# Projection prologue: the rotated heads' chain spread over three turns, moments and first scores moved ahead

**Profile.** One profiled execution on the slowest core, in us unless ns is written; L12 is line 12 of the kernel. 1 busy time (PEld: TensorE's weight loads), 2 busy tenths in 40 slices (PEclk: granted clock), 3 DMA queues, 4 the chain that ended last, 5 costly groups with the idle time before them and its releaser, 6 DMA issues. The chain is left out here.

```text
span 745.4 us, 15875 instructions
## 1 busy us (share of the span) xinstructions
PE 604.3 (81%) x6060; PEld 244.8 (33%) x6060; DVE 492.0 (66%) x1144; ACT 486.0 (65%) x746; POOL 324.6 (44%) x427
## 2 busy tenths in 40 slices
PE   4787788830478898998998898989998888987997
PEld 3333333310222222323222233222223333334775
DVE  4668776699348598786798976968995333432511
ACT  3576666611266687777887877887887776773342
POOL 2378767743279583564766445766200000000100
PEclk9988687975599999999999999999999999998999
DMA  7022124471000308303124423031135423000011
GB/s 206 1 85 85 43 91 124 139 238 43 3 1 2 86 16 140 99 15 76 41 47 99 107 52 87 1 87 45 42 86 103 96 67 94 23 28 6 29 43 42
DMA packets 30689, 50.70 MB, mean 68 GB/s; under 512 B 2928, under 2 KB 22416, under 8 KB 27536
## 3 DMA queue, kind: packets, MB, share of 16 engines
q1 hardware_dynamic: 30608, 49.63, 26.0%
HBM read 36.47 MB, written 13.11 MB: 67 GB/s over the span
## 5 line engine op out<-in xcount | busy, mean ns | idle before, releaser
L1321 ACT ACTIVATE probs<-ps_s 128x1024 f32<-128x1024 f32 (+3 forms) x352 | 268.4, 816 | 45.9 <-PE ps_s L1192 44.2
L351 DVE MATCH_REPLACE8 index<-best,index 128x256 f32<-128x256 f32 (+7 forms) x256 | 188.2, 743 | 0.0
L348 DVE MAX8 best<-index 128x8 f32<-128x256 f32 (+7 forms) x256 | 180.5, 747 | 11.5 <-DVEq L206 11.4
L1208 PE MATMUL ps_o<-probs,v_op 128*9 128x512 f32 (+3 forms) x1536 | 161.7, 494 | 5.3 <-ACT out_t L1328 4.8
L1188 PE MATMUL ps_s<-hidden_t,identb 64*64 64x512 bf16 (+3 forms) x1408 | 121.9, 344 | 31.0 <-ACT probs L1321 27.3
L268 PE MATMUL dots_ps<-idx 64*128 64x512 f32 (+3 forms) x384 | 94.2, 569 | 36.0 <-ACT relu L279 33.2
L1192 PE MATMUL ps_s<-q_op,k_op 51*64 51x512 bf16 (+3 forms) x1408 | 117.1, 329 | 0.3 <-issue 0.3
L327 POOL TENSOR_TENSOR index<-index,relu 128x512 f32<-128x512 f32 (+3 forms) x108 | 108.5, 1004 | 9.0
L279 ACT ACTIVATE relu<-dots_ps 128x1024 f32<-128x1024 f32 (+3 forms) x96 | 78.0, 813 | 49.5 <-PE dots_ps L268 35.0
L1188 PEld LDWEIGHTS ps_s<-hidden_t,identb 64*64 64x64 bf16 x1408 | 41.0, 106 | 147.8 <-ACT probs L1321 88.2
L324 POOL TENSOR_SCALAR relu<-relu,iw_cur 128x512 f32<-128x512 f32 (+3 forms) x108 | 64.5, 597 | 43.9 <-POOLq L206 43.7
(11 more groups left out here) (106 smaller groups left out, 680.7 us busy)
## 6 DMA issues: line engine op xcount, KB each, us to landing
q_op<-q_parts SPq DMA_DIRECT2D x32, 192.0 KB
k_op<-k_parts SPq DMA_DIRECT2D x32, 192.0 KB
index_rows<-kept SPq DMA_DIRECT2D x6, 768.0 KB, 5.0
q_op<-q_parts SPq DMA_DIRECT2D x32, 128.0 KB
k_op<-k_parts SPq DMA_DIRECT2D x32, 128.0 KB
q_parts<-parts SPq DMA_DIRECT2D x8, 384.0 KB, 2.7
k_parts<-parts SPq DMA_DIRECT2D x8, 384.0 KB, 2.6
idx<-index_rows SPq DMA_DIRECT2D x6, 512.0 KB, 7.5
```

The source lines that it names most:

```text
L348: chain.mark(nc.vector.max(self.best[:, e], scores))
L351: chain.mark(nc.vector.match_replace(scores, self.best[:, e], scores, TAKEN))
L1208: last = nc.tensor.matmul(ps_o[VW * hl:VW * hl + DK + 1, t0 - BANK * g:BANK], v_op[:, b % 2, j, HL * hg + hl, :], probs[:, k % PB, hl, 0:w ...
L1321: nc.scalar.activation(probs[:, k % PB, 2 * p:2 * p + 2, 0:wd], pair_banks[(2 * k + p) % banks][:, :, 0:wd], ACT.Exp, scale=LOGIT_SCALE).t ...
```

**Starting point.**

| | before |
|---|---|
| median of 3 runs | 745.3 us (742.4 to 745.48) |
| the profiled execution | 747.15 us, span 745.4 us |
| TensorE busy, mean granted clock | 604.3 us (81%), 0.926 |
| VectorE / ScalarE / GpSimd busy | 492.0 / 486.0 / 324.6 us |

**Reference program.**

```python
B, S, D = 4, 1024, 128;  N_HEADS, D_K = 16, 8;  IDX_HEADS, IDX_DIM, TOP_K = 4, 64, 64
h = layernorm(x)
Q, K, V = split(h @ qkv_w.T)                      # 16 heads of 8
Q, K = rope(Q), rope(K)
iq, ik, iw = h @ iq_w.T, h @ ik_w.T, h @ iw_w.T   # 4 index heads of 64, one key, 4 weights
dots = einsum('bthd,bsd->bths', iq, ik)
index_scores = sum(relu(dots) * iw[..., None], axis=2)
masked = where(causal, -1e9, index_scores)
top_mask = the 64 largest of each row of masked
attn = softmax(Q K^T / sqrt(8) + where(top_mask, 0, -1e30))
x = x + (attn V) @ wo_w.T
```

**Change tried.** Groups now pass through the prologue's loop in three turns: head products of group m - 1 come at the beginning of turn m on TensorE, rope products follow the same turn, `rot` is made at the end of that turn, and the parts are made in turn m + 1, high and rest at its beginning, middle and low in the middle. ScalarE normalises two groups ahead, and the loops of ScalarE and GpSimd get one turn more. The values' products come after the index queries and their scores. VectorE collects the moments of all groups in the first turn, and groups 3 to 7 get their inverse roots in one set of GpSimd operations. The tables for rope are loaded after all rows of x.

The chunks of batch 0 are no longer laid out by the rounds that need them: their places are in proportion to width + 150 over the first 0.52 of the slots, which puts all 24 in turns 1 to 4 (7, 6, 6 and 5 of them). The rounds go from the fraction 0.11 to 1.05 of the slots instead of 0.05 to 1.25: after the last turn one round stays instead of four. The first 8 chunks of batch 1 (its tiles 0 to 3) move out of attention of batch 0 into the four slots of turn 7, two in each; there they are weighed by GpSimd as in attention. The other 16 chunks of batch 1 are laid out over the first 0.54 of the steps of batch 0, as in later batches.

```diff
-FIRST_END = 1.25
+FIRST_START, FIRST_END = 0.11, 1.05
+FIRST_SCORES = 0.52
@@ plan_first
-    start = windows(0.05, FIRST_END)
+    start = windows(FIRST_START, FIRST_END)
-    for c, aim in enumerate(chunk_times(start, 0.0)):
-        chunks_at[max(1, min(slots - 1, int(aim * slots + 1)))].append(c)
+    costs = [wd + 150 for _, _, wd, _ in CHUNKS]
+    for c in range(NCHUNK):
+        chunks_at[int(FIRST_SCORES * slots * sum(costs[:c]) / sum(costs))].append(c)
@@ chunks_of
-    if b == 0:
-        out = [(1, c) for c in [*FIRST_AT.get(k, []), *CHUNKS_AT[k]]]
-    else:
-        out = [(b + 1, c) for c in BEHIND_AT[k]]
+    out = [(b + 1, c) for c in BEHIND_AT[k]]
+SECOND_AT = {SLOTS * (2 * B - 1 - FIRST) + x: AHEAD[at:at + 2] for x, at in enumerate(range(0, len(AHEAD), 2))}
@@ project_and_select_first, sync
-            load(1)
+            for n in range(1, NA):
+                load(n)
...
-                if m:
+                if m >= 2:
                     for a in (0, 1):
-                        store(m - 1, a)
+                        store(m - 2, a)
@@ vector
             for m in range(NA + 1):
-                if m + 2 < NA:
-                    moments(m + 2)
                 if m == 0:
                     mask_gram()
+                    collect(2)
+                    moments(2)
                     sum_rows()
+                    collect(3)
                     multiply_heads()
+                    for n in range(4, NA):
+                        collect(n)
+                    moments(3)
...
-                fill(m, 0)
-                fill(m, 1)
                 if m:
                     rope(m - 1, 0)
                     rope(m - 1, 1)
-                fill(m, 2)
-                fill(m, 3)
+                for q in range(SLOTS):
+                    fill(m, q)
@@ scalar
-            for m in range(NA + 1):
-                if m + 1 < NA:
-                    normalise(m + 1)
+            normalise(1)
+            for m in range(NA + 2):
+                if m >= 2:
+                    for a in range(2):
+                        high(m - 2, a)
                 if m < NA:
                     keep_index(m, 2)
                     keep_index(m, 3)
-                    values(m, 0)
-                    values(m, 1)
                 fill(m, 0)
...
                 fill(m, 1)
-                if m:
-                    for a in range(2):
-                        high(m - 1, a)
+                if m >= 2:
+                    middle(m - 2, 0)
+                    middle(m - 2, 1)
+                if m < NA:
+                    values(m, 0)
+                    values(m, 1)
                 fill(m, 2)
-                if m:
-                    middle(m - 1, 0)
-                    middle(m - 1, 1)
+                if m + 2 < NA:
+                    normalise(m + 2)
                 fill(m, 3)
@@ gpsimd
+                if m >= 2:
+                    rest_of(m - 2, 0)
+                    rest_of(m - 2, 1)
                 fill(m, 0)
                 fill(m, 1)
-                if m:
+                if m >= 2:
+                    low(m - 2, 0)
+                    low(m - 2, 1)
+                fill(m, 2)
+                if 1 <= m <= NA:
                     rotate(m - 1, 0)
                     rotate(m - 1, 1)
-                    rest_of(m - 1, 0)
-                    rest_of(m - 1, 1)
-                fill(m, 2)
-                if m:
-                    low(m - 1, 0)
-                    low(m - 1, 1)
                 fill(m, 3)
@@ tensor
             for m in range(NA + 1):
+                if m:
+                    head_phase(m - 1)
                 if m < NA:
-                    index_phase(m)
+                    index_queries(m)
                 fill(m, 0)
...
+                fill(m, 1)
+                if m < NA:
+                    value_phase(m)
-                fill(m, 1)
-                if m:
-                    head_phase(m - 1)
                 fill(m, 2)
                 fill(m, 3)
@@ attend_all, gpsimd
-            sel.begin_combine(chain, 1)
             for b in range(B - 1):
                 place_values(b + 1)
-                for c in BEHIND if b else range(NCHUNK):
+                for c in BEHIND:
                     sel.combine(pool, chain, b + 1, c)
```

More of the change, by code:

```diff
@@ L69, in windows @@
     return [first + (last - first) * sum(PAIR_COST[:p]) / COST_SUM for p in range(PAIRS + 1)]
[L72 to L80, removed]
 NTURN = 6
@@ L87 @@
 TURNS = {0: (2, 3), 1: (4, 5)}
-FIRST_AT = {0: range(0, 1), 1: range(1, 3), 2: range(3, EARLY)}
 AHEAD = [c for c, chunk in enumerate(CHUNKS) if chunk[0] < 4]
@@ L105, in plan_batch @@
     start = windows(0.0, 0.955)
[L106 to L109, removed]
     events = {}
@@ L117, in plan_batch @@
         events.setdefault((p, min(ROUNDS, r)), []).append((what, n))
-    return chunks_at, events
+    return events
 SLOTS = 4
@@ L143, in plan_first @@
     return chunks_at, rounds_at
-CHUNKS_AT, EVENTS = plan_batch()
+EVENTS = plan_batch()
 def laid_out(chunks, first, last):
@@ L393, in project_and_select_first @@
         sin = sb("sin", [P, S], F32)
-        power = sb("power", [P, NT], F32)
+        power = sb("power", [P, NA, NT], F32)
         same_head = sb("same_head", [P, P], F32)
@@ L401, in project_and_select_first @@
         xs = rows[:].rearrange("p b (g j) d -> p (b g) j d", g=GROUPS)
[L402 to L406, removed]
+        stats = sb("stats", [P, NA, NT, 6], F32)
+        mv = sb("mv", [P, NA, NT, 2], F32)
+        rstd = sb("rstd", [P, NA, NT], F32)
+        shift = sb("shift", [P, NA, NT], F32)
+        var = sb("var", [P, NA, NT], F32)
         xn = sb("xn", [P, NT, D], F32)
@@ L452, in project_and_select_first @@
         block = ctx.enter_context(nc.Block())
+        NORMED = (range(0, 1), range(1, 2), range(2, 3), range(3, NA))
         NHEAD, NINDEX = 4, 5
@@ L461, in project_and_select_first @@
         BANK_OF = {"iq0": 5, "iq1": 0, "ik": 5}
-        MADE = {"iq0": 1, "iq1": 2, "ik": 5}
+        MADE = {"iq0": 1, "iq1": 2, "ik": 3}
         def slot(m, q):
-            return SLOTS * (m - FIRST) + q if m >= FIRST else None
+            return SLOTS * (m - FIRST) + q if FIRST <= m <= NA else None
         @block.sync
@@ L494, in _ @@
             sp.dma_start(identb[:], t["identb"]).then_inc(s_tab, 16)
-            for n in range(2, NA):
-                load(n)
-            for m in range(NA + 1):
+            for m in range(NA + 2):
                 if m < NA:
                     store_index(m)
-                if m == NA - 1:
+                if m == NA - 2:
                     sp.wait_ge(s_st[1], 16 * 2)
@@ L526, in fill, with collect, moments @@
                         sel.select(dve, picks, 0, p, r)
-            def moments(n):
-                x = xs[:, n]
+            def collect(n):
                 dve.wait_ge(s_x[n], 16)
-                dve.wait_ge(s_var, n)
                 for j in range(NT):
-                    chain.mark(nc.vector.bn_stats(stats[:, j], x[:, j]))
+                    chain.mark(nc.vector.bn_stats(stats[:, n, j], xs[:, n, j]))
+            def moments(group):
                 chain.wait()
[L535 to L539, removed]
+                for n in NORMED[group]:
+                    for j in range(NT):
+                        last = nc.vector.bn_aggr(mv[:, n, j], stats[:, n, j])
                 last.then_inc(s_var, 1)
@@ L591, in _ @@
             nc.vector.memset(q_op[:], 0.0).then_inc(s_init, 1)
+            collect(0)
             moments(0)
+            collect(1)
             moments(1)
             for m in range(NA + 1):
-                if m + 2 < NA:
-                    moments(m + 2)
                 if m == 0:
                     mask_gram()
+                    collect(2)
+                    moments(2)
                     sum_rows()
+                    collect(3)
                     multiply_heads()
+                    for n in range(4, NA):
+                        collect(n)
+                    moments(3)
                 if m == 1:
                     largest_head()
+                    nc.vector.memset(k_op[:], 1.0).then_inc(s_init, 1)
+                    dve.wait_ge(s_tab, 48)
                 if m == 2:
                     bound_row()
-                fill(m, 0)
-                fill(m, 1)
                 if m:
-                    if m == 1:
-                        nc.vector.memset(k_op[:], 1.0).then_inc(s_init, 1)
-                        dve.wait_ge(s_tab, 48)
                     rope(m - 1, 0)
                     rope(m - 1, 1)
-                fill(m, 2)
-                fill(m, 3)
+                for q in range(SLOTS):
+                    fill(m, q)
             for p, r in FIRST_ROUNDS[-1]:
@@ L627, in fill @@
                         sel.keep_positive(act, 0, c)
+                    for c in SECOND_AT.get(slot(m, q), ()):
+                        sel.keep_positive(act, 1, c)
             def normalise(n):
```

(42 more changed lines are left out.)

**After the run.** Change in run time: -3.1%.

The changed kernel takes 722.05 us (718.73 to 723.35) against 745.39 us before: a ratio of 0.969, 95% interval 0.9649 to 0.9731. The profiled execution took 723.35 us, span 721.6 us.

A forecast was written before the change was run, and what follows sets the result against it. The prediction saw no full engine in the prologue, with one group's chain inside one turn making VectorE and ScalarE wait. 745.3 - 10 (earlier attention start) - 8 (batch 0) = 727 us, 8 times in 10 between 713 and 740.

The forecast's parts named there:

- 10 us from an earlier start of attention: Prologue: attention was to start about 10 us earlier, 15 us recovered from VectorE's waits less 5 us for turn 7.
- 8 us from batch 0: Attention of batch 0: 8 us counted from overlapping waits, VectorE's 11.4 us for first scores and relu's 10.9 us for GpSimd's sums.
- the 15 us inside the other term: Prologue: 15 of VectorE's 34.1 us of waits for head products were to come back, net of the late start.
- 5 for the eight chunks in turn 7: Turn 7: GpSimd's sums for eight chunks of batch 1 were to delay the last rope products by some 5 us.
- The step that failed: Prologue, 20 to 160 us: spreading one group's chain over turns was to remove most of VectorE's 34.1 and ScalarE's 35.5 us waits.
- The feared side: Turns 1 to 4 and turn 7 stretch by 25 us in all on crowded chunks, eating both gains: about 752 us.
- the 20 us forecast: Turns 1 to 4, with the 24 chunks pressed in, were to become ScalarE's and last about 20 us each.

**Why the prediction held, and which of its steps did not.**

727 us was forecast and 722.05 us measured. The sum was 10 us from an earlier start of attention and 8 us from batch 0; measured were 7.65 and 16.46 us. The two places of the gain were right. That the total came out within 5 us is in part luck: batch 0 gave twice its term, and the 15 us inside the other term came for the most part from elsewhere than forecast.

**The main cause.** Before the change, 16 of batch 1's 24 score chunks (dots on TensorE, relu on ScalarE, weighting and sums on GpSimd) lay in the first eleven of the 48 steps of attention of batch 0, and between the first and second output copies GpSimd was busy 33.44 of 36 us. TensorE and ScalarE take logits, dots and relu in program order, so attention stood behind those sums. With the eight chunks back in their old places and all else changed, batch 0 took 141.35 us, as before the change (141.86), against 125.40 with the change. With all 24 chunks laid out evenly in batch 0 it took 132.10 us: 9.25 us were crowding, and by subtraction 6.70 us were the work of the eight chunks, which the prologue now does. With 24 operations of GpSimd left out in the crowded places batch 0 fell by 8.0 us, and with even places the same omission changed nothing (132.10 us): for most of the crowding GpSimd set the pace. How it did so is in part open. With the relief TensorE's granted clock in that stretch was 1.00 instead of 0.86, and its 255 matmuls took 24.31 instead of 28.28 us; no run tells this from the waits. By medians, the other parts of the change bring 745 to 746 us to 730.13, and moving the chunks brings that to 722.05; even places, without the move, gave 719.07.

**The mis-sized term.** The prediction counted 8 us in batch 0 from two waits, VectorE's 11.4 us for first scores and relu's 10.9 us for GpSimd's sums. The term measured 16.46 us. The first wait was beside the point: with even places VectorE still waited 9.8 us for scores while the stretch between the copies took 21.2 us instead of 35.5. The second wait pointed at GpSimd, but its length was not the price: with the eight chunks back relu waited only 4.8 us for the sums, and the stretch took 35.3 us all the same. What told more was the busy share of the stretch, GpSimd at 93%. And the sum had no term for the work of the eight chunks that leaves attention, the 6.70 us above.

**The start of attention, 10 us forecast, 7.65 measured.** The 10 us were 15 from the reordered prologue less 5 for the eight chunks in turn 7. Four profiled executions of that prologue without the eight chunks started attention at 173.80, 173.82, 175.67 and 178.14 us, 17.8 to 13.5 us earlier than before the change. The eight chunks cost 183.99 - 178.14 = 5.9 us against the last of them, whose granted clock from 30 to 50 us was that of the changed kernel (0.74), and 8.3 to 10.2 us against the others (1.00). Both parts are near their forecast, as far as single executions tell. The eight chunks act as forecast: VectorE waited 6.46 us for the last head products, and without the eight chunks it did not wait for them. ScalarE's timeline in turn 7 has the last relu but one behind GpSimd's sums:

```profile
154.44 1.02 ACT L261 ACTIVATE relu<-dots_ps 128x1024 f32<-128x1024 f32 x1 [2.73 <-POOL index L309]
```

TensorE's timeline there, and then busy times by stretch, in which the granted clock is the number behind GpSimd's instructions, 0.50 and 0.64:

```profile
151.76 1.13 PE L250 MATMUL dots_ps<-idx 64*128 64x512 f32 x4 [0.91 <-ACT relu L261]
155.51 2.08 PE L250 MATMUL dots_ps<-idx 64*128 64x512 f32 x4 [2.62 <-ACT relu L261]
157.52 5.76 PE L775 MATMUL psx<-xT,w 128*128 128x512 f32 x8
```

```profile
155.50:157.50 2.00, 1.99 (x4) 0.51 (x4) 0.00 (x0) 0.00 (x0) 1.92 (x3) 0.50 0.49 138
157.50:163.30 5.80, 5.79 (x10) 2.23 (x8) 1.29 (x2) 2.26 (x3) 5.47 (x8) 0.64 0.29 61
```

The last dots waited 2.62 us for that relu, and the head products stood behind the dots. When TensorE resumed its clock was granted at 0.50, the lower of its two levels (1.2 and 2.4 GHz); the head products then took 5.76 us at 0.64. The Trainium skill, "TensorE: Matmul & The Clock Gate", section "HAM oscillation — how this bites in real kernels", describes a clock that falls in waits and makes the work after them slow. These rows agree with it: 0.50 stands behind a wait of 2.62 us, and eight such head products had taken 3.70 us at 1.00 in the kernel before. But this slow clock is no part of what the eight chunks cost: without them the same head products took 5.99 us at 0.61.

**The step that failed** is where the 15 us come from. The prediction took them out of VectorE's 34.1 us ahead of rope products, since the chain no longer hangs in one turn. ScalarE's waits for `rot` did go (35.5 to 2.4 us), but VectorE's ahead of rope products were 28.3 us without the eight chunks and 24.0 + 13.5 = 37.5 us with them, over the whole prologue. VectorE waits in turns 2 to 4, which took 19.3, 24.3 and 20.0 us from one group's rope products to the next without the eight chunks. The prediction said that ScalarE would set them. ScalarE was busy 18.1, 18.0 and 17.7 us in them, the most of the engines in the first and third; in the second TensorE was, 20.2 us at a granted clock of 0.72. So that ScalarE sets all three is not shown. VectorE's waits in the whole prologue, before, and then with chain, moments and lists changed but the eight chunks left in attention:

```profile
DVE by_cos L548 <- PE psx L780: 34.1, 12, 9.7
DVE gram_sq L562 <- PE psx L837: 4.8, 1, 4.8
DVE bound L579 <- PE psx L847: 4.6, 1, 4.6
DVE stats L533 <- DMA rows<-in_x: 4.1, 2, 2.6
...
DVE head_sum L569 <- PE psx L842: 0.5, 1, 0.5
```

```profile
DVE by_cos L554 <- POOL rot L753: 23.5, 3, 10.1
DVE by_cos L554 <- PE psx L800: 4.8, 4, 3.8
DVE gram L561 <- PE psx L848: 3.2, 1, 3.2
...
DVE stats L539 <- DMA rows<-in_x: 1.5, 1, 1.5
DVE gram_sq L568 <- PE psx L854: 1.3, 1, 1.3
```

The set-up waits of the first two turns fell from 4.8 + 4.6 + 4.1 + 0.5 = 14.0 us to 6.0 us, those ahead of rope products by 5.8 us, and VectorE's busy time from 139.2 to 135.3 us, most of it in the write-outs of the picks (7.6 to 4.8 us). 8.0 + 5.8 + 3.9 = 17.7 us of the 17.8. So by this sum the set-up (the order of moments, loads and bound) gave more than the waits that the chain was to end. That is bookkeeping of one engine, not an experiment: the moments' order was not run apart from the chain. The runs of the parts point the same way. With chain, moments and loads changed but the lists as before, set-up waits fell by 6.9 us (14.0 to 7.1) and those ahead of rope products by only 1.4 us (34.1 to 32.7), while VectorE waited 5.8 us for scores that had not been late before; with only the lists changed, the waits ahead of rope products fell by 5.0 us (to 29.1) and those of the set-up grew by 3.3 (to 17.3). In time they need each other: the first gave 740.69 us, the second no difference (745.56 us), both together 730.13 us.

**The feared side** was a stretch of 25 us in the crowded turns 1 to 4 and turn 7. Turn 7 stretched, by 5.9 us against the execution with a like clock; turns 2 to 4 took 21.5, 24.0 and 18.6 us in the changed kernel, near the 20 us forecast.

**What to carry to other kernels.**

Look for the full engine stretch by stretch: an engine busy 44% of the span was busy 93% of a stretch of 36 us, and relieving it there shortened the kernel. The Trainium skill says in "Perfetto Trace Analysis", section "Optimization Strategy", that the most-contended engine can change over a kernel's regimes, and this trace agrees: GpSimd is the least busy engine over the span and, at 33.44 of 36 us, the busiest in that stretch. Side work of a main loop is worth spreading evenly over the steps that can hide it: here that gave as short a time (719.07 us) as moving a third of it to another phase (722.05 us), which must pay for it there. And where VectorE's waits make up a sum, add up all of them: by the sum above, the short ones of the set-up gave 8.0 us and the large one 5.8.

**What the runs showed of the hardware.**

The write-out of picks of one tile (a tensor_scalar from f32 to bf16, 128x768) took 1,514 ns before and 552 ns after. Before, GpSimd ran `parts` and sums beside it; after, GpSimd stood idle. No run changed only that. VectorE's timeline and GpSimd's, before:

```profile
143.16 2.21 DVE L355 TENSOR_SCALAR hidden<-index 128x640 bf16<-128x640 f32 x2
```

```profile
142.44 2.52 POOL L730 TENSOR_TENSOR parts<-rest,parts 128x512 bf16<-128x512 f32 x2
144.92 2.99 POOL L317 TENSOR_TENSOR index<-index,relu 128x512 f32<-128x512 f32 x2
```

After, VectorE's timeline and then GpSimd's:

```profile
134.04 0.95 DVE L337 TENSOR_SCALAR hidden<-index 128x640 bf16<-128x640 f32 x2
```

```profile
129.43 2.50 POOL L728 TENSOR_TENSOR rot<-by_cos,by_sin 128x512 f32<-128x512 f32 x2
138.60 1.16 POOL L716 TENSOR_TENSOR rest<-rot,parts 128x512 f32<-128x512 f32 x1 [6.68 <-ACT parts L646]
```

The Trainium skill, "Advanced Engine Details and Errata", section "Mode Summary", says that VectorE's second SBUF port is shared with GpSimd, and that GpSimd's instructions and VectorE's two-port ones block each other; 2.21 against 0.95 us for the same two tiles agrees with it.

The same prologue, executed in two kernels that differ only in attention, ended at 173.82 and 178.14 us. TensorE's granted clock from 30 to 50 us was 1.00 in the first and 0.74 in the second, where turns 1 and 2 together were longer (34.3 against 30.5 us). A third such execution had a clock of 1.00 there and ended at 175.67 us. So single profiles of this prologue can lie some 4 us apart without any edit.
